# Layer norm output of four attention stages by ScalarE activations with scale and bias columns, VectorE keeping the moments

### What is the reference?

```python
def _layernorm(x, axis=-1, eps=1e-05):
    m = jnp.mean(x, axis=axis, keepdims=True)
    v = jnp.var(x, axis=axis, keepdims=True)
    return (x - m) / jnp.sqrt(v + eps)

x = x + L0_xattn(_layernorm(x), ctx)     # cross attention over 257 keys, one head
x = x + L0_attn(_layernorm(x))           # linear attention, 16 heads, causal
x = L0_ffn(...)                          # 8 experts, top 2
x = x + L1_xattn(_layernorm(x), ctx)     # picks a best key for each token, then attends
x = x + L1_attn(_layernorm(x))           # rotary causal softmax attention, 16 heads
x = L1_ffn(...)                          # 8 experts, top 1
```

### What was edited?

`Z` of the four attention stages is made by ScalarE, as Identity(x * rstd + lessmean). GpSimd computes lessmean = -mean * rstd with two more small operations, in all 48 layer norms. The layer norms of the two expert stages are still put out by VectorE.

```diff
+        lessmean = sb("lessmean", [P, TPG])
+        def act_layernorm_output(act, n, source, target, done):
+            act.wait_ge(lessmean_ready, 2 * n + 2)
+            for t in range(TPG):
+                nc.scalar.activation(target(t), source(t), ACT.Identity, bias=lessmean[:, t:t + 1], scale=rstd[:, t:t + 1]
+                                     ).then_inc(done, 1)

-        def layernorm_rstd(pool, n, eps):
+        def layernorm_rstd(pool, n, eps, used=None, count=0):
             wait_alone(pool, moments_ready, n + 1)
+            if used is not None:
+                pool.wait_ge(used, count)
             ...   # variance, then rstd by pow
+            nc.gpsimd.tensor_scalar(lessmean[:, :], moments[:, :, 0], -1.0, None, ALU.mult).then_inc(lessmean_ready, 1)
+            pool.wait_ge(lessmean_ready, 2 * n + 1)
+            pool.wait_ge(rstd_ready, n + 1)
+            nc.gpsimd.tensor_tensor(lessmean[:, :], lessmean[:, :], rstd[:, :], ALU.mult).then_inc(lessmean_ready, 1)
```

`layernorm_moments` on VectorE now also waits, ahead of `bn_aggr`, until GpSimd has made the previous lessmean. In every attention stage `normalise_x` moves from VectorE to ScalarE:

```diff
# cross_attention_0, ScalarE
                         def front(g):
+                            normalise_x(g)
                             copy_zT(g)
+                            normalise_x(g + 1)
                             copy_q(g, 0)
                             copy_qk(g, 0)
                         def turn(g, s, more, ahead):
                             ...
                             exponential(g, 3)
+                            if ahead:
+                                normalise_x(g + 2)
                             copy_probsT(g, 2)
                             copy_probsT(g, 3)
# cross_attention_0, VectorE
                             find_shift(g, 2)
-                            if ahead:
-                                normalise_x(g + 2)
                             normalise(g, 0)
# linear_attention, ScalarE
                                 front_4(g + 1, 1 - s)
+                            if ahead:
+                                normalise_x(g + 2)
# linear_attention, VectorE
                             att.dve_weigh(dve, bsteps, g, 3)
-                            if ahead:
-                                normalise_x(g + 2)
                             att.dve_normalise(dve, bsteps, g, 2)
# cross_attention_1, ScalarE
                                 spread_k(g + 1, 1)
+                            if 0 <= g + 3 < GROUPS:
+                                normalise_x(g + 3)
                             if now:
                                 att.act_copy_ST(act, g, 3)
# cross_attention_1, VectorE
                                 att.dve_normalise(dve, bsteps, g, 2)
-                            if 0 <= g + 3 < GROUPS:
-                                normalise_x(g + 3)
                             if next_:
                                 values(g + 1, (g + 1) % 2)
# rotary_attention, ScalarE
                             att.act_copy_ST(act, g, 3)
+                            if ahead:
+                                normalise_x(g + 2)
                             if more:
                                 copy_v(g + 1)
                                 spread_k(g + 1, 1 - s, 2)
                                 spread_k(g + 1, 1 - s, 3)
                         def front_0(g):
+                            normalise_x(g)
                             front(g)
+                            normalise_x(g + 1)
                             copy_v(g)
# rotary_attention, VectorE
                             att.dve_normalise(dve, bsteps, g, 2)
-                            if ahead:
-                                normalise_x(g + 2)
                             att.dve_normalise(dve, bsteps, g, 3)
```

More of the change, by code:

```diff
@@ L157, in build @@
         rstd_ready = sem("rstd_ready")
+        lessmean_ready = sem("lessmean_ready")
         def wait_alone(eng, s, value):
@@ L162, in wait_alone, with layernorm_moments @@
             eng.nop(nofuse=True)
-        def layernorm_moments(dve, steps, source):
+        def layernorm_moments(dve, steps, source, n=None):
+            if n is not None:
+                dve.wait_ge(moments_ready, n)
             for t in range(TPG):
@@ L170, in layernorm_moments @@
                     steps.settle()
+                    if n is not None:
+                        dve.wait_ge(lessmean_ready, 2 * n)
                     dve.nop(nofuse=True)
@@ L187, in layernorm @@
         def layernorm(dve, steps, n, source, target, target_free, done):
-            layernorm_moments(dve, steps, source)
+            layernorm_moments(dve, steps, source, n)
             layernorm_output(dve, n, source, target, target_free, done)
-        def layernorm_rstd(pool, n, eps):
+        def act_layernorm_output(act, n, source, target, done):
[4 more added lines that the diff above has]
+        def layernorm_rstd(pool, n, eps, used=None, count=0):
             wait_alone(pool, moments_ready, n + 1)
+            if used is not None:
+                pool.wait_ge(used, count)
             nc.gpsimd.tensor_scalar(variance[:, :], moments[:, :, 1], eps, None, ALU.add).then_inc(variance_ready, 1)
@@ L631, in _, with normalise_x @@
                     def _(act):
+                        def normalise_x(g):
+                            act.wait_ge(zT_ready, g)
+                            act_layernorm_output(act, norm0 + g, lambda t: x_tile(g, t), lambda t: Z[:, t, :], z_ready)
                         def copy_zT(g):
@@ L699, in moments_of_x @@
                             fsteps.start(g)
-                            layernorm_moments(dve, fsteps, lambda t: x_tile(g, t))
+                            layernorm_moments(dve, fsteps, lambda t: x_tile(g, t), norm0 + g)
                             fsteps.end()
-                        def normalise_x(g):
-                            layernorm_output(dve, norm0 + g, lambda t: x_tile(g, t), lambda t: Z[:, t, :],
-                                             lambda: dve.wait_ge(zT_ready, g), z_ready)
                         def find_shift(g, t):
@@ L749, in _ @@
                         moments_of_x(0)
-                        normalise_x(0)
                         nc.vector.memset(V[:, :, :, DH:HW], 1.0)
@@ L756, in _ @@
                         moments_of_x(1)
-                        normalise_x(1)
                         turns(dve, lambda g: None, turn, lambda g: att.dve_add(dve, g, bias_added))
@@ L762, in front @@
                         def front(g):
-                            layernorm_rstd(pool, norm0 + g, 1e-5)
+                            layernorm_rstd(pool, norm0 + g, 1e-5, z_ready, TPG * (g))
                             pool.wait_ge(z_ready, TPG * g + TPG)
@@ L950, in front @@
                             moments_of_x(g)
-                            normalise_x(g)
                             front_2(g, 0)
@@ L955, in front @@
                             moments_of_x(g + 1)
-                            normalise_x(g + 1)
                         def turn(g, s, more, ahead):
@@ L1211, in moments_1 @@
                             steps.start(g)
-                            layernorm_moments(dve, steps, lambda t: x_tile(g, t))
+                            layernorm_moments(dve, steps, lambda t: x_tile(g, t), norm0 + 2 * g)
                         def output_1(g):
@@ L1220, in moments_2 @@
                             dve.wait_ge(z_ready, TPG * g + TPG)
-                            layernorm_moments(dve, steps, lambda t: Z[:, t, :])
+                            layernorm_moments(dve, steps, lambda t: Z[:, t, :], norm0 + 2 * g + 1)
                         def output_2(g):
@@ L1524, in turn @@
                                 spread_k(g + 1, 3)
+                        normalise_x(0)
                         for g in range(-2, GROUPS):
@@ L1626, in _ @@
                             if g + 1 < GROUPS:
-                                layernorm_rstd(pool, norm0 + g + 1, 1e-5)
+                                layernorm_rstd(pool, norm0 + g + 1, 1e-5, z_ready, TPG * g + TPG)
                             gather(g)
@@ L1843, in first @@
                         def first(g):
-                            layernorm_rstd(pool, norm0 + g, 1e-5)
+                            layernorm_rstd(pool, norm0 + g, 1e-5, z_ready, TPG * (g))
                             rotate(g, 0)
-                            layernorm_rstd(pool, norm0 + g + 1, 1e-5)
+                            layernorm_rstd(pool, norm0 + g + 1, 1e-5, z_ready, TPG * (g + 1))
                         def turn(g, s, more, ahead):
@@ L1851, in turn @@
                             if ahead:
-                                layernorm_rstd(pool, norm0 + g + 2, 1e-5)
+                                layernorm_rstd(pool, norm0 + g + 2, 1e-5, z_ready, TPG * (g + 2))
                         turns(pool, first, turn, lambda g: None)
```

### What does the profiler show before the change?

The page is one execution under the profiler, slowest core; times in us unless marked ns, Lnnn a source line. Parts: engine busy times, 40 slices in busy tenths (PEclk is TensorE's granted clock), DMA queues, the critical chain, the costliest instruction groups (busy, mean ns, idle before and its releaser), DMA issues. The chain is left out here.

```text
span 1130.3 us, 33315 instructions
## 1 busy us (share of the span) xinstructions
PE 904.7 (80%) x14062; PEld 636.2 (56%) x14062; DVE 596.6 (53%) x2091; ACT 421.4 (37%) x742; POOL 231.4 (20%) x281
## 2 busy tenths in 40 slices
PE   5999857774999999999577877768888859989910
PEld 2555536663677777777155555536665637766610
DVE  3445357775566655653475675547665645531122
ACT  2344334440445445543143343414444423334400
POOL 2114011111111101010231122022111026620055
PEclk9799979998899999999598898969988968989965
DMA  6877811114100000000343440010100010013324
GB/s 255 293 270 275 320 26 44 44 44 119 57 1 1 1 1 1 2 1 1 108 148 86 112 136 22 3 30 14 25 14 23 14 57 29 28 47 111 104 77 90
DMA packets 46435, 85.68 MB, mean 76 GB/s; under 512 B 5576, under 2 KB 27336, under 8 KB 45768
## 3 DMA queue, kind: packets, MB, share of 16 engines
q1 hardware_dynamic: 43216, 77.26, 21.2%
q0 software_dynamic: 3072, 6.30, 2.1%
HBM read 68.07 MB, written 8.65 MB: 68 GB/s over the span
## 5 line engine op out<-in xcount | busy, mean ns | idle before, releaser
L1114 PEld LDWEIGHTS bank<-ew,f_hidden 128*128 128x128 f32 x1024 | 124.1, 192 | 29.7 <-issue 29.7
L193 POOL TENSOR_SCALAR variance<-moments 128x4 f32<-128x4 f32 x48 | 11.0, 228 | 603.8 <-DVE moments L172 603.8
L1172 ACT ACTIVATE f_hidden<-bank,small 128x512 f32<-128x512 f32 x128 | 87.2, 687 | 103.7 <-PE bank L1103 103.0
L1114 PE MATMUL bank<-ew,f_hidden 128*128 128x128 f32 x1024 | 124.3, 275 | 0.0
L1103 PE MATMUL bank<-f_zT,ew 128*128 128x512 f32 x256 | 123.4, 605 | 0.0
L1273 DVE SCALAR_TENSOR_TENSOR X<-bank,f_share,X 128x128 f32<-128x128 f32 x256 | 72.0, 344 | 95.6 <-PE bank L1114 95.6
L357 ACT ACTIVATE S<-S 128x512 f32<-128x512 f32 x64 | 40.4, 631 | 135.8 <-DVE S L342 135.8
L319 PE MATMUL bank<-KX,qT 32*32 32x128 f32 x2048 | 81.4, 303 | 2.5 <-issue 2.4
L319 PEld LDWEIGHTS bank<-KX,qT 32*32 32x32 f32 x2048 | 65.2, 119 | 13.9 <-issue 9.4
L338 DVE TENSOR_REDUCE top<-bank 128x16 f32<-128x512 f32 x64 | 44.2, 691 | 43.6 <-PE bank L319 42.7
L2115 ACT ACTIVATE f_hidden<-bank,small 128x512 f32<-128x512 f32 x64 | 43.9, 687 | 55.6 <-PE bank L2043 54.1
(11 more groups left out here) (210 smaller groups left out, 1706.6 us busy)
## 6 DMA issues: line engine op xcount, KB each, us to landing
keysT<-ctxT_dram SPq DMA_DIRECT2D x64, 514.0 KB, 5.3
c_keysN<-ctxN_dram SPq DMA_DIRECT2D x32, 512.0 KB, 5.6
VX<-V SPq DMA_DIRECT2D x64, 72.0 KB
f_w<-g_w_dram SPq DMA_DIRECT2D x16, 256.0 KB, 3.6
ew<-f_w_dram SPq DMA_DIRECT2D x2, 1024.0 KB, 11.7
QX<-qT SPq DMA_DIRECT2D x32, 64.0 KB
rowspace_dram<-zeros SPq DMA_DIRECT2D x8, 256.0 KB, 2.8
f_places<-rowspace_dram SPq DMA_DIRECT2D x8, 256.0 KB, 3.2
```

The source lines that it names most:

```text
L1114: mm = nc.tensor.matmul(bank[6 + k][:, t * D:(t + 1) * D], hidden[:, e % 4, f, t * P:(t + 1) * P], ew2[:, at:at + D], start=(f == 0), stop ...
L1172: nc.scalar.activation(hidden[:, e % 4, f, :], bank[2 + 2 * (e % 2) + f][:, :], ACT.Gelu, bias=W("f_b1")[:, 2 * e + f:2 * e + f + 1]).then ...
```

### How long did it take before?

| | us |
|---|---|
| median of 3 runs | 1127.55 (1127.27 to 1137.07) |
| the profiled execution | 1132.13, span 1130.3 |
| TensorE matmul busy | 904.7 (80%), mean granted clock 0.896 |
| VectorE busy | 596.6 (53%) |
| ScalarE busy | 421.4 (37%) |
| GpSimd busy | 231.4 (20%) |

### Did it help?

Run time went up by 6.2%.

| | before | after |
|---|---|---|
| median, us | 1127.41 (4 runs) | 1198.57 (1196.84 to 1202.91, 4 runs) |
| profiled span, us | 1130.3 | 1197.3 |
| TensorE busy, us; mean granted clock | 904.7; 0.896 | 933.8; 0.859 |
| VectorE busy, us | 596.6 | 565.5 |
| ScalarE busy, us | 421.4 | 471.1 |

The ratio after to before is 1.0625, 95% interval 1.055 to 1.07: 71 us slower, where 18.5 were forecast.

What follows compares the result with a forecast made beforehand. No engine is full in the attention stages; short ScalarE and VectorE hand-overs hold up TensorE's program order. Terms 5 + 3 + 3.5 + 6 + 3 = 20.5 us, less 2 us from VectorE, gave 1146 us, between 1131 and 1160.

Steps and rivals of the forecast that it cites:

- Direction and places: Whole kernel: slower by over 1% at chance 0.70, from later ScalarE copies in first cross attention, second, and rotary stage.
- The size of ScalarE's operation: ScalarE in the attention stages: 0.25 us of queue per tile, 1.0 us a group, estimated from a 0.36 us 256-column copy.
- a delay was priced at its own length: First cross attention: output ahead of the copy of probabilities for tile 2 costs about 0.8 us in six turns, 5 us.
- the wait for lessmean: Second cross attention: last copy and key spreads slip 3 us, mostly hidden before the next logits; 0.7 us in five turns, 3.5.
- Rotary stage: Output ahead of the key spreads costs 1.1 us in six turns, 6 us, plus 3 us at the front.
- The start of the first cross attention: ScalarE waits for the rest of X, moments and rstd before copying the query: 14.2 becomes about 17.5, 3 us.
- GpSimd's two operations: Layer norms: GpSimd's two new operations make ScalarE's outputs about 0.5 us later.
- Linear attention: Output is last in ScalarE's turn, where ScalarE waits anyway, so it costs nothing.
- The 2 us that the shorter VectorE turns were to give back: VectorE loses four operations, 1.11 us a group, but rarely gates TensorE there; only 2 us come back.

### Why was the prediction wrong?

**The main cause.** The change made the kernel 71 us slower (ratio 1.0625, 1.055 to 1.07) because ScalarE runs in program order and the layer norm's output, in the second cross attention and the rotary stage together with a wait for its input, was put in front of copies that TensorE waits for. TensorE's waits grew, and its granted clock fell with them (mean 0.896 to 0.859): the same 14062 matmuls were busy 29 us longer. With the same operations at places where ScalarE is idle, and the moments taken earlier in two stages, the kernel took 1129.9 us, 0.9988 (0.9947 to 1.003) of before. So the loss came from the place of the operations and the waits they inherit, not from their amount. That the amount is wholly free is not shown: in that kernel the starts of the first cross attention and of the rotary stage were still 3.3 and 3.8 us longer than before, and the early moments had shortened the start of the second cross attention by 5.4 us, which they might have done in the kernel before as well.

**Direction and places: right.** It was forecast slower, by delays of ScalarE's copies in the first cross attention, the second, and the rotary stage. These three hold 61 of the 67 us between the two profiled spans (24.8, 16.6 and 19.8). The price of a delay in them was wrong.

**The size of ScalarE's operation: wrong.** The prediction took 0.25 us of queue for a tile, from a copy of 256 columns of 0.36 us, so 1.0 us a group. Four tiles took 1.64 us (479 ns for one, overlapping). The Trainium skill's page "ScalarE: Activation LUTs", section "What ACT_TABLE_LOAD costs", gives a fixed part of 186 ns, 0.833 ns an element and about 93 ns more for each scale or bias that is a column; worked out for 128 elements and two columns that is an estimate of 479 ns, and the trace agrees. The copies that served as a measure have no such columns.

**The step that failed most: a delay was priced at its own length.** The sum put 0.8 us on each of six turns of the first cross attention, 5 us. The turns cost 18.3 us. TensorE's wait was 1.38 us a turn, 8.3 us in six. The rest is its granted clock: the same 1002 matmuls of these turns were busy 95.6 us instead of 85.7, and in the stage the clock fell from a mean of 0.89 to 0.80 (full is 2.4 GHz, the low level 1.2 GHz). The prediction had no term for the clock. Before, three of six turns were 13.6 to 14.1 us long and three 16.3 to 17.4; in the changed kernel all six were 17.9 to 18.8, each with a stretch at the low level after the wait. That this is the queue time's doing was shown in the kernel before: four activations on unused data at the same place, waiting for nothing, gave turns of 110.6 us in six where the change gave 110.3 and before 92.0. That the clock multiplies it: two activations instead of four still lost 13.4 of the 18.6 us; and a matmul added to the wait of the changed kernel shortened the stage from 162 to 154 us (in one execution each), with a turn of 15.0 us at full clock (13.6 and the delay) beside one of 18.8 us at 0.77. The Trainium skill's page "TensorE: Matmul & The Clock Gate", section "What's actually happening", says that "the default state is throttled, and activity releases the throttle"; the filled waits agree, if not in every turn. In this stage, then, the clock was a price on top of each new wait of TensorE. Why some of those turns keep the full clock and others lose it was not settled.

**Second cross attention: the wait for lessmean was seen and dismissed.** The prediction said that the copies slip by 3 us and that most of it is hidden, since the next logits start later anyway; 0.7 us a turn in five turns, 3.5 us. The turns lost 12.6 us. ScalarE stood still for 2.36 us in each of five turns for lessmean, then needed 1.65, and TensorE waited for the last copy of weights, which it needs ahead of those logits (1.4 us in one turn, 2.2 in two others). Of the 12.6 us, 3.3 are the same matmuls busy longer at a lower clock (101.5 and 104.8 us), the rest is idle time. The prediction looked at the logits and not at the matmuls before them. With VectorE's moments taken at the start of the turn this wait is gone and the turns lose 2.1 us; four activations on unused data in the kernel before, with no wait, lost 1.6.

**Rotary stage: right place, half the size.** 1.1 us in each of six turns, 6 us, was forecast, and 3 us at its front. The front cost 3.1 us (first to second copy of `zT`: 12.1 to 15.1 us), the turns 16.4. In them TensorE is idle 8.0 us longer, near the 6 forecast, and its matmuls are busy 8.3 us longer (101.5 and 109.8 us) at a clock of 0.86 instead of 0.92, for which the sum had no term. Four activations on unused data in the kernel before made 9.8 us of the 16.4, and about 6 us left when lessmean was made early.

**The start of the first cross attention: right cause, a third short.** ScalarE's wait for the second group's layer norm ahead of the query was forecast to bring the first copy of the query from 14.2 to 17.5 us. It came at 18.9: 1.6 us were lost ahead of the first copy of `zT` already (11.4 and 13.1 us), the other 3.1 behind it.

**What held, and what stays open.** GpSimd's two operations: 0.5 us later forecast, 0.6 measured. Linear attention, forecast at nothing, took 4.7 us more in the changed kernel's profile; in four kernels with that stage's code unchanged from it it took 133.2 to 136.9 us, against 134.2 before, so no cost of it is shown. The 2 us that the shorter VectorE turns were to give back were not measured by themselves.

### What carries over to other kernels?

On an engine that runs in order, moving an operation there costs what stands behind it: look for the place where the engine waits for nothing that comes later, and make its inputs ready before that place. Price every new wait of TensorE at more than its length when the stage already touches the lower clock: here 0.6 us of wait in each turn made six turns 13.4 us longer, and 1.4 us of wait 18.3. An activation with scale and bias columns on 128 columns costs 0.4 us of queue, so four small ones are more than one copy of 512 columns (0.6 us).

### What did the runs show of the hardware?

In the first cross attention, with the output behind the last copies of probabilities, TensorE was busy 12.6 us of a turn of 13.6 and its clock was 1.00. With a wait of 0.6 or 1.4 us more in each turn the mean of most turns was 0.77 to 0.79, and the same matmuls were busy 15.7 to 16.4 us. No single idle stretch within these turns was longer than 1.4 us. In the four kernels with such a wait and no filler all 24 turns had a stretch at the low level (means of 0.87 or less); in the three kernels without it, the one before among them, 12 of 18 turns had a mean of 0.96 or more. I had not expected waits as short as that to matter.

These are two turns of the changed kernel in which the level falls, with TensorE's busy time in the second column:

```profile
44.42:62.50 18.08, 15.73 (x170) 9.01 (x169) 6.39 (x27) 7.58 (x24) 2.79 (x5) 0.78 0.69 235
62.50:81.31 18.81, 16.44 (x170) 9.30 (x169) 6.41 (x27) 7.57 (x24) 2.80 (x5) 0.77 0.64 216
```
